# One resampling stream over the whole sample in a two-layer convolution and scan kernel

## The edit

W's steps between the first two and the end are no longer two separate pieces (units 105 to 191, and 0 to 87 of the next plan), each levelled for itself. They are one stream from unit 85 over the end of the plan to unit 79 of the next, placed by `spread`: group by group it adds steps until the running sum of planned PE work meets the mean of the stream's whole stretch. The first two steps move from unit 97 and on to units 82 and 83. S is pressed into units 3 to 60 (87 before), D is widened to units 92 to 139 (100 before), DW moves from 60 to 56 and DG from 98 to 62. The loads of the next sample's t1 (WLD) are issued at unit 80 instead of 91 and gain a wait for the last reader of the buffer.

```diff
-W_HEAD = 72
-S_LAST, W_FIRST, W_LAST, D_FIRST, D_LAST = 87, 105, 87, 100, 139
+S_LAST, W_FIRST, W_LAST, D_FIRST, D_LAST = 60, 82, 79, 92, 139
...
-DW_AT = 60
+DW_AT, DG_AT = 56, 62
...
+def spread(steps, lo, n, rows):
+
+    end = NC8 * NU
+    load = loads(0, end - 1, rows)
+    groups = {}
+    for p in range(lo, lo + n):
+        groups.setdefault((p - 1) // 3, []).append(p)
+    work = sum(load[p % end] for p in range(lo, lo + n)) + sum(PE_US[st[0]] for st in steps)
+    out, todo, ahead_by = [], list(steps), 0.0
+    for slots in groups.values():
+        ahead_by += sum(load[p % end] for p in slots) - work / n * len(slots)
+        share = max(-ahead_by, 0.0) / len(slots)
+        for i, p in enumerate(slots):
+            while todo and ahead_by + PE_US[todo[0][0]] / 2 <= -share * (len(slots) - 1 - i):
+                ahead_by += PE_US[todo[0][0]]
+                out.append((p, todo.pop(0)))
+    return out + [(lo + n - 1, st) for st in todo]
...
-        rows += [(DW_AT, ("DW", 0)), (D_FIRST - 6, ("DLD", 0)), (D_FIRST - 2, ("DG", 0))] + even(d_steps(), D_FIRST, D_LAST)
+        rows += [(DW_AT, ("DW", 0)), (DG_AT, ("DG", 0)), (D_FIRST - 6, ("DLD", 0))] + even(d_steps(), D_FIRST, D_LAST)
         rows += [(D_LAST + 5, ("DG1", 0)), (D_LAST + 10, ("DG2", 0))]
     if w_tail:
-        rows += level(w[W_HEAD:], 0, W_LAST, rows + list(beside))
+        rows += [(p - NC8 * NU, st) for p, st in W_ROWS if p >= NC8 * NU]
     if w_head:
-        rows += [(S_LAST + 4, ("WLD", 0)), (W_FIRST - 3, ("WG", 0))] + even(w[:2], W_FIRST - 8, W_FIRST - 6)
-        rows += level(w[2:W_HEAD], W_FIRST, NC8 * NU - 1, rows + list(beside))
+        rows += [(W_LAST + 1, ("WLD", 0)), (W_FIRST + 1, ("WG", 0))] + [r for r in W_ROWS if r[0] < NC8 * NU]
     return rows
+
+
+def w_rows():
+
+    rows = stage_rows(True, False, False, True)
+    for k in range(NC8):
+        rows += mamba_rows(k) + [(k * NU + OUT_AT, ("OUT", k))]
+    w = w_steps()
+    return even(w[:2], W_FIRST, W_FIRST + 1) + spread(w[2:], W_FIRST + 3, NC8 * NU - 2 - (W_FIRST - W_LAST), rows)
...
+W_ROWS = w_rows()
+W_HEAD = sum(p < NC8 * NU for p, _ in W_ROWS)
...
-    return [st for p, st in stage_rows(True, True, False, False) if 90 <= p <= 140]
+    return [st for p, st in stage_rows(True, True, False, False) if S_LAST < p <= 140]
...
                 if name == "WLD":
 
+                    if ("W_up", NB - 1) in st.at and not st.whole_w:
+                        sp.wait_ge(pe_conv, st.done(st.at["W_up", NB - 1]))
+                        sp.sem_inc(sp_passed, 1)
                     for p in range(2):
```

## What the kernel has to compute

```python
# layer 0, with gn the group normalization
xu = upsample_by_2_in_the_Fourier_domain(gn(x))
h = xu @ W1.T + b1
h = coef[:, 0] + coef[:, 1] * h + coef[:, 2] * (h * h)
h = h @ W2.T + b2
x = x + lowpass_in_the_Fourier_domain(h)[:, ::2, ::2]
# layer 1: a Mamba block over the 4096 tokens of a sample
xz = gn(x) @ W_in.T;  xs, z = split(xz)
xc = silu(causal_conv3(xs) + conv_b)
dt, Bm, Cm = split(xc @ W_x.T)
delta = softplus(dt @ W_dt.T + b_dt)
h_t = exp(delta * A) * h_(t-1) + delta * Bm * xc      # 192 x 16 states
y = (h * Cm).sum(states) + xc * D
x = x + (y * silu(z)) @ W_out.T
```

## The kernel as it stood

| | before |
|---|---|
| median of 3 runs | 6276.55 us (6271.82 to 6277.77) |
| profiled execution, its own time | 6274.24 us |
| span of the profile | 6272.4 us |
| PE busy | 6018.2 us (96%) |
| DVE busy | 5612.7 us (89%) |
| POOL busy | 5210.9 us (83%) |
| ACT busy | 5098.6 us (81%) |
| granted TensorE clock, mean | 0.969 |

### Profiler output for the unedited kernel

How to read it: one execution, slowest core, us unless ns; L and a number is a source line. 1 busy time by engine, 2 the same in 40 slices (tenths; PEclk the granted TensorE clock), 3 DMA queues, 4 the chain that set the end, 5 groups by cost and what they waited for, 6 DMA issues and landing times. The chain is left out here.

```text
span 6272.4 us, 101148 instructions
## 1 busy us (share of the span) xinstructions
PE 6018.2 (96%) x32260; PEld 3119.1 (50%) x32260; DVE 5612.7 (89%) x5483; ACT 5098.6 (81%) x8658; POOL 5210.9 (83%) x5092
## 2 busy tenths in 40 slices
PE   8999999999999999999999999999999999999876
PEld 5645545455454555555454554545545455554322
DVE  0089999999999999999999999999999999999998
ACT  4578888888888888888888888888888888887765
POOL 0078888888888888888888888888898888899998
PEclk9999999999999999999999999999999999998666
DMA  3367676676767767676676767667686676767563
GB/s 95 89 162 172 161 168 159 162 169 161 181 145 169 163 159 175 157 175 152 164 169 162 172 156 169 155 164 172 154 184 146 165 169 160 171 150 162 135 141 76
DMA packets 805842, 983.38 MB, mean 157 GB/s; under 512 B 391258, under 2 KB 417542, under 8 KB 805318
## 3 DMA queue, kind: packets, MB, share of 16 engines
q1 hardware_dynamic: 805318, 976.92, 66.5%
HBM read 717.71 MB, written 259.00 MB: 156 GB/s over the span
## 5 line engine op out<-in xcount | busy, mean ns | idle before, releaser
L1186 POOL TENSOR_TENSOR hc<-hs,cs 128x512 f32<-128x512 f32 x3072 | 3838.0, 1273 | 614.6 <-PE py L856 316.7
L1145 DVE TENSOR_TENSOR_SCAN hs<-av,state,b 128x512 f32<-128x512 f32 x2688 | 3256.5, 1260 | 17.9 <-POOL state L1190 11.2
L1009 ACT ACTIVATE av<-rep_d,nega 128x512 f32<-128x512 f32 x3072 | 2096.1, 713 | 26.5 <-DVE hs L1145 21.8
L1135 DVE TENSOR_TENSOR b<-rep_u,pb 128x1024 f32<-128x1024 f32 x1024 | 1247.2, 1218 | 283.3 <-PE pb L847 278.0
L856 PE MATMUL py<-hc,rsel 128*32 128x512 f32 x6144 | 1136.1, 631 | 88.8 <-POOL hc L1186 83.0
L770 PE MATMUL cb<-xu,w1a 96*128 96x392 f32 x2400 | 982.0, 512 | 10.4 <-ACT g L957 6.2
L775 PEld LDWEIGHTS cb<-w2c,g 128*98 128x98 f32 x9600 | 884.6, 167 | 169.9 <-issue 107.0
L775 PE MATMUL cb<-w2c,g 128*98 128x96 f32 x9600 | 909.4, 251 | 17.5 <-ACT g L957 9.3
L957 ACT ACTIVATE g<-cb,b1a 128x392 f32<-128x392 f32 x1200 | 679.9, 580 | 87.0 <-PE cb L770 79.1
L811 PE MATMUL cb<-xn,wtap 96*96 96x512 f32 x1536 | 725.0, 608 | 8.4 <-ACT xcs L983 6.3
L1138 DVE TENSOR_TENSOR b<-rep_u,pb 128x512 f32<-128x512 f32 x1024 | 702.1, 686 | 0.0
(11 more groups left out here) (110 smaller groups left out, 6806.5 us busy)
## 6 DMA issues: line engine op xcount, KB each, us to landing
rep_d<-delta_scratch SPq DMA_DIRECT2D x512, 384.0 KB, 7.1
rep_u<-deltax_scratch SPq DMA_DIRECT2D x512, 384.0 KB, 6.3
cs<-c_scratch SPq DMA_DIRECT2D x512, 256.0 KB, 6.0
delta_scratch<-dlt SPq DMA_DIRECT2D x128, 384.0 KB, 3.1
deltax_scratch<-dlt SPq DMA_DIRECT2D x128, 384.0 KB, 9.0
t1r<-t_scratch SPq DMA_DIRECT2D x160, 240.0 KB, 6.6
v_scratch<-v2s SPq DMA_DIRECT2D x192, 192.0 KB
xb<-in_x SPq DMA_DIRECT2D x128, 192.0 KB, 4.7
```

What stands on the lines that cost most here:

```text
L1009: act.activation(av[:, n % NAV, :], rep_d[:, k % 2, j, :], ACT.Exp, scale=nega[:, q, j:j + 1])\
L1135: dve.tensor_tensor(b3[:, 0:2, :], rep_u[:, k % 2, 3 * hf:3 * hf + 2, :], pb[:, None, :].broadcast_to([128, 2, T]), ALU.mult).then_inc(dve ...
L1145: dve.tensor_tensor_scan(hs[:, n % NHS, :], av[:, n % NAV, :], b3[:, n % 3, :], start, ALU.mult, ALU.add)\
L1186: pool.tensor_tensor(hc[:, n % NHC, :], hs[:, n % NHS, :], cs[:, k % 2, g % NQ, :], ALU.mult)\
```

## A guess before measuring

PE was taken to bound the sample loop. Of 11.4 us freed a sample, 6.5 would be won in 14 samples (91 us); less 8 us for the head, 83 us, giving 6193 us, range 6125 to 6265.

## On the chip

Run time stayed within half a per cent, down by 0.16%.

The changed kernel takes 6266.84 us (median of 20 runs, 6258.21 to 6276.04) against 6277.14 us before (20 runs, 6270.98 to 6284.54). The ratio is 0.9984 with a 95% interval of 0.9977 to 0.9991: 10 us faster, 74 us short of the forecast.

What follows compares the result with a forecast made beforehand.

Steps and rivals of the forecast that it cites:

- the price put on the loads of t1r: In the sample loop, late t1r loads together with closer-balanced PE and DVE were to lose 4 to 5 us of 11.4.
- a tighter loop: In the sample loop, PE and DVE, with work only 6 us apart, would wait for each other more often than before.
- the filler: Warm matmuls on PE, 48 or 11.4 us a sample; nearly all were expected to vanish as other groups passed 4.8 us.
- a longer head: Before the loop, about eight more steps were to cost 8 us; the tail sample, bound by DVE, would not repay them.
- the sign: Whole kernel: chances of 0.82 faster, 0.07 within 0.2%, 0.11 slower than before.
- two units, under 4 us: The first t1r loads were to be issued this far before their reader, where they take 6.6 us to land.
- the worth of the stream: In the loop, PE's work was to fall from about 367 to 356 us a sample, 6 above DVE's.
- the stretch that DVE bounds: From 2734 to 2782 us, DVE runs at 23.22 and then 24.00 of 24.00 us; warm matmuls fill up PE.

## Review

### Why the prediction was wrong

**The main cause.** The forecast was 6193 us and the kernel took 6266.84. The step that failed is the price put on the loads of t1r, W's input, which the change issues closer to their reader: they and a tighter loop together were to cost 4 to 5 us a sample, 69 us in all. The loads alone cost 8.2 us a sample, 115 us in all: with nothing changed but their issue, moved from unit 80 to unit 71, the kernel took 6151.67 us. A second step failed with it: the filler (matmuls without use, added where little PE work is planned) was to vanish nearly all, and what stayed cost 44 us. Against this, the kernel with the loads early and no filler won 170 us, where the forecast's sum without the 69 gives 152 (160 for the filler less 8 for a longer head). So 46 + 44 - 18 = 72 us of the 74 that were missing are accounted for. The forecast had the sign right by a small margin, as some 170 us won met 159 lost.

**Why the loads came later than counted.** The prediction gave them two units, under 4 us, before their reader; at 6.6 us to land that is a wait of 2.6 us or a little more. The trace shows a lead of 1.1 us and a wait of 5.15 us. SP issues DMAs in the order of its program, and one unit ahead of the loads stands the store of W's last step, which waits until ACT has evicted it; SP stood 2.4 us for that. Without it the lead would have been about 3.5 us (an estimate, 1.1 + 2.4), close to what was counted. With the end of one W stream at unit 79 and the start of the next at 82, the new loads hang on the old stream's last result, though they need none of it: issued nine units earlier they were in time. The units of a plan are places in an order, not times; that the store stands before the loads can be read from the diff (W ends at unit 79, the loads stand at 80) and SP's program.

**What follows the wait was not counted.** Two things come on top of PE's idle time. First the clock: in the 24 us around the wait the granted clock is 0.86, in the four behind it 0.53, near the lower of the two levels (1.2 against 2.4 GHz), and matmuls that took 2.81 us before the wait took 4.02 us after it. With the same wait filled by 24 useless matmuls the kernel took 6233.69 us, so the clock makes about 33 of the 115 us; 29 of them can be read from the two slowed groups behind the wait. The Trainium skill, "TensorE: Matmul & The Clock Gate", section "HAM oscillation — how this bites in real kernels", describes this: a wait for a DMA lets the clock fall, and the work behind it starts slow, at every such wait. The trace agrees, with 0.86 granted and 4.02 us for 2.81. Second, DVE stands in order behind a small bias add that needs a PE step behind the wait: 6.94 us there and 2.52 us at the next product, 9.46 us of standing for 5.15 us of missing data.

**Right in mechanism: the worth of the stream.** The prediction said that PE bounded the loop, that 11.4 us of its time a sample was filler in the stretch that DVE bounds, and that moving work there sets that time free. 14 x 11.4 = 160 us was the full sum. With the loads early and no filler the kernel took 6107.33 us, 170 us under before. A cost of engines that wait for each other in a tighter loop did not appear: DVE's waits for PE's broadcast fell from 278.0 to 171.1 us by the change and to 136.2 with the loads early and no filler, where DVE was busy for 370 of 385 us instead of 362, and PE's idle time in these 385 us fell from 5.1 to 3.4 us. One reading was loose: in the stretch from 2734 to 2782 us of the kernel before, the stream was said to have no step, but its first two stand there (0.88 us each, from 2765.96 us), which does not change the sum.

**Half right: the filler vanishes.** The warm matmuls, which fill groups with little planned PE work, fell from 48 a sample to 18 (20 in a window of 385 us, where they took 5.9 us instead of 11.4); what stayed was counted at nothing. The prediction reasoned from the mean load, but the filler is added where a single group of three units is planned under 4.8 us, and the stream meets the mean only in its running sum, so a group behind an overfull one comes out short and is filled up: in the changed plan 14 of the 18 stand in four groups of 3.49 to 4.24 planned us, each right behind one of 6.93 to 7.18. Removing the filler that was left, with the loads early, took the time from 6151.67 to 6107.33 us: 44 us.

**Filler is not all alike.** In the kernel before, taking all of it away made the time longer, 6290.58 against 6277.65 us: there it stood where DVE bounds (busy for 24.00 of 24 us with and without it), and the clock, 1.00 with it, fell to 0.72 without it. That the lower clock makes all of the 13 us was not tested by itself. So the gain was never in dropping the filler; it was in placing work where the filler had stood.

**Mis-sized: the longer head.** The eight more steps ahead of the loop were counted as 8 us. The first scan starts at 333.0 us instead of 328.8, so it is about 4.2 us.

### What to carry to other kernels

When a schedule is moved, follow each moved load through its issuing queue: what stands ahead of it there, what that waits for, and how far the issue then leads the reader; a lead in schedule slots is no lead in microseconds. Where the bounding engine waits once per iteration, price the wait with what stands behind it: the clock after the gap, and every engine that is held in order. Here filler matmuls paid where another engine bounded the stretch (13 us longer without them) and cost where PE did (44 us), so filler has to be decided again when the work around it moves.

### What the runs showed that was not expected

A wait of 5.15 us of PE in each sample left the mean granted clock of the whole launch at 0.961 against 0.969 before, yet the lower clock behind it cost about 33 us, 0.5% of the time. And with the work level, PE kept a granted clock of 1.00 over a sample without one filler matmul, although the kernel before lost it (0.72 over 24 us) where its own were left out.
